# Context tiles transposed by DMA between the heads' own transfers, in a fused Perceiver layer

## The diff under test

In the queue's program six transposes by DMA (high and low part of batches 1, 2 and 3) are put between a head's `turn_hi` and `turn_lo`, at heads 12, 13, 28, 29, 44 and 45. The twelve groups of TensorE transposes and VectorE copies go, with their waits; the scores of a batch's first head and the denominator column wait for the transfers in their place. Each transfer moves a whole part, 128 x 2048 f16.

```diff
-        TURNS = (12, 13, 14, 15, 25, 27, 29, 31, 41, 43, 45, 47)
+        TURNS = {12: (1, 0), 13: (1, 1), 28: (2, 0), 29: (2, 1), 44: (3, 0), 45: (3, 1)}
...
+            def turn_context(b, part):
+
+                sp.wait_ge(S(("c_cast", "c_sub")[part]), 4 * b)
+                if part == 0 and b == 3:
+
+                    sp.wait_ge(S("o_mm"), H)
+                sp.dma_start_transpose(c_of(b, 2 + part), c_of(b, part).rearrange("p t d -> p (t d)")).then_inc(S(("turned_hi", "turned_lo")[part]), 16)
+
...
             for i in range(NHEADS):
                 turn_hi(i)
+                if i in TURNS:
+                    turn_context(*TURNS[i])
                 turn_lo(i)
                 if i in LOADS:
                     load_weights(LOADS.index(i))
...
-                    act.wait_ge(S("turn_mm"), 4 * b - 1)
+                    act.wait_ge(S("turned_hi"), 16 * b)
...
-            def turned_out(n, bank):
-
-                b, part, t0 = 1 + n // 4, 2 + n % 2, n // 2 % 2 * 8
-                dve.wait_ge(S("turn_mm"), n + 1)
-                V.tensor_copy(c_of(b, part)[:, t0:t0 + 8, :].rearrange("p t d -> p (t d)"),
-                              ps[:, bank, :].bitcast(F16)).then_inc(S("turned"), 1)
...
-            def turn_tiles(n, bank):
-
-                b, part, half = 1 + n // 4, n % 2, n // 2 % 2
-                t0 = 8 * half
-                if part == 0:
-                    pe.wait_ge(S("c_cast"), 4 * (b - 1) + 2 * half + 2)
-                else:
-                    pe.wait_ge(S("c_sub"), 4 * (b - 1) + 2 * half + 2)
-                for t in range(8):
-                    last = T.transpose(ps[:, bank, :].bitcast(F16)[:, t * P:(t + 1) * P],
-                                       c_of(b, part)[:, t0 + t, :], ident16[:, :])
-                last.then_inc(S("turn_mm"), 1)
...
-                    pe.wait_ge(S("turned"), 4 * b)
+                    pe.wait_ge(S("turned_hi"), 16 * b)
+                    pe.wait_ge(S("turned_lo"), 16 * b)
...
-                elif i in TURNS:
-                    pe.wait_ge(S("y_acc"), i - 4)
-                    turn_tiles(TURNS.index(i), spare_bank(i))
```

More of the change, by code:

```diff
@@ L1133, in _ @@
                     query_both(i + 4, spare_bank(i))
-                elif i in TURNS:
-                    turned_out(TURNS.index(i), spare_bank(i))
                 elif i == 50:
@@ L1516, in _ @@
                         pe.wait_ge(S("ql_ready"), i + 5)
-                    elif i in TURNS:
-                        pe.wait_ge(S("turned"), TURNS.index(i) + 1)
                     elif i == 50:
```

## The program it belongs to

```python
# x (4,128,128), context (4,2048,128): 4 batches, 16 heads of 64; 64 (batch, head) pairs in all
q, k, v = to_heads(xn @ Wq), to_heads(cn @ Wk), to_heads(cn @ Wv)   # xn, cn: layer norms of x, context
k, v = concatenate(null_k, k), concatenate(null_v, v)               # 2049 keys
sim = einsum('bhid,bhjd->bhij', q * scale, k)
attn = softmax(where(mask, sim, -max))
out = einsum('bhij,bhjd->bhid', attn, v)                            # merged over heads, @ Wo, layer norm
x = x + _ln(out @ Wo)
x = x + small_attention(layernorm(x))       # causal, squared scores
x = x + expert_ffn(layernorm(x))            # 8 experts, gelu
```

## Where the time went without the edit

| | before |
|---|---|
| median of 3 runs | 456.46 us |
| the profiled execution's own time | 455.88 us |
| its span | 454.1 us |
| TensorE (PE) busy | 423.2 us (93%) |
| VectorE (DVE) busy | 385.2 us (85%) |
| ScalarE (ACT) busy | 339.5 us (75%) |
| GpSimd (POOL) busy | 325.7 us (72%) |
| DMA queue q1, share of 16 engines | 95.1%, 76.87 MB |
| transposes by DMA | 64 of `ph`, 64 of `pl`; 5.0 and 4.9 us to landing |
| context tiles transposed on PE, line 1392 | 96, from 100.0 to 300.0 us |
| their copies by DVE, line 883 | 12, 675 ns each |

### Its profile

The page is one execution under the profiler, slowest core; times in us unless marked ns, Lnnn a source line. Parts: engine busy times, 40 slices in busy tenths (PEclk is TensorE's granted clock), DMA queues, the critical chain, the costliest instruction groups (busy, mean ns, idle before and its releaser), DMA issues.

```text
span 454.1 us, 11872 instructions
## 1 busy us (share of the span) xinstructions
PE 423.2 (93%) x4747; PEld 317.6 (70%) x4747; DVE 385.2 (85%) x887; ACT 339.5 (75%) x432; POOL 325.7 (72%) x196
## 2 busy tenths in 40 slices
PE   5898999999999999999999999999999999987564
PEld 4754776677777777777776777777767677786454
DVE  5887899889888999998889899989787998875753
ACT  2778757997787899887688997798877877794342
POOL 1545677767778977777889987768979999994210
PEclk9999999999999999999999999999999999999788
DMA  8919989999999999999999999999999999992000
GB/s 270 379 38 160 190 176 186 179 164 170 187 181 185 189 181 195 178 209 177 203 188 205 211 179 203 201 204 209 185 193 219 196 192 179 199 197 39 2 2 23
DMA packets 276751, 79.72 MB, mean 176 GB/s; under 512 B 267431, under 2 KB 274392, under 8 KB 276312
## 3 DMA queue, kind: packets, MB, share of 16 engines
q1 hardware_dynamic: 274696, 76.87, 95.1%
q10 hardware_dynamic: 2000, 2.10, 1.5%
HBM read 11.58 MB, written 0.26 MB: 26 GB/s over the span
## 4 chain that ended last, share of the span: by engine, by line
PE 51%; DMA 20%; DVE 15%; ACT 7%; issue 5%; POOL 2%; SPq 1%; ACTq 0%; DVEq 0%
PE ps L1294 49%; DMA ring<-pl 13%; DVE mx L898 4%; DMA ring<-ph 4%; ACT pw L530 3%; POOL pl L367 2%; DMA cs<-in_Wkv 2%; ACT ph L539 2%; DMA cs<-in_w 1%; PE ps L1392 1%; DVE ql L1018 1%; DVE y L932 1%; DVE ql L1003 1%; DVE cs L1046 1%; DVE absorb L748 1%
## 5 line engine op out<-in xcount | busy, mean ns | idle before, releaser
L367 POOL TENSOR_TENSOR pl<-pw,ph 128x1024 f16<-128x1024 f32 x128 | 272.5, 2150 | 77.2 <-ACT ph L539 49.6
L1294 PE MATMUL ps<-ring,cs 128*128 128x128 f16 x3072 | 182.7, 219 | 1.3 <-ACT wvo L520 0.7
L530 ACT ACTIVATE pw<-ps,negm 128x1024 f32<-128x1024 f32 x128 | 135.5, 1109 | 61.7 <-DVE negm L902 61.6
L1294 PEld LDWEIGHTS ps<-ring,cs 128*128 128x128 f16 x3072 | 176.8, 98 | 4.1 <-ACT wvo L520 1.5
L898 DVE TENSOR_REDUCE mx<-ps 128x1 f32<-128x1024 f32 x128 | 154.3, 1221 | 21.3 <-PE ps L1294 18.4
L1294 PE MATMUL ps<-cs,qh 128*128 128x512 f16 x512 | 142.0, 379 | 0.7 <-ACT pw L530 0.6
L539 ACT ACTIVATE ph<-pw 128x1024 f16<-128x1024 f32 x128 | 128.1, 1054 | 8.9 <-DMA ring<-ph 8.8
L1294 PEld LDWEIGHTS ps<-cs,qh 128*128 128x128 f16 x512 | 47.7, 98 | 50.9 <-issue 4.8
L1294 PE MATMUL ps<-cs,ql 128*128 128x512 f16 x256 | 76.1, 379 | 0.0
L1294 PEld LDWEIGHTS ps<-cs,ql 128*128 128x128 f16 x256 | 25.1, 98 | 30.2
L1294 PEld LDWEIGHTS ps<-wvo,osb 128*128 128x128 f32 x128 | 23.4, 190 | 15.9 <-DVE osb L917 8.5
(11 more groups left out here) (215 smaller groups left out, 379.3 us busy)
## 6 DMA issues: line engine op xcount, KB each, us to landing
cx<-in_ctx SPq DMA_DIRECT2D x3, 1024.0 KB, 13.0
cx<-in_w SPq DMA_DIRECT2D x8, 256.0 KB, 3.2
cs<-in_w SPq DMA_DIRECT2D x8, 256.0 KB, 3.4
cx<-in_ctx SPq DMA_DIRECT2D x2, 512.0 KB, 7.4
cs<-in_Wkv ACTq DMA_DIRECT2D x2, 512.0 KB, 8.9
ring<-ph SPq DMA_TRANSPOSE x64, 5.0
ring<-pl SPq DMA_TRANSPOSE x64, 4.9
cs<-in_Wo ACTq DMA_DIRECT2D x1, 512.0 KB, 12.5
```

Source lines behind the costliest of these rows:

```text
L367: G.tensor_tensor(pl[:, i % 2, keys], pw[:, unit % 4, :], ph[:, i % 2, keys], ALU.subtract).then_inc(S("pl_ready"), 1)
L530: A.activation(pw[:, unit % 4, :], region(unit), ACT.Exp, bias=negm[:, i:i + 1]).then_inc(S("p32_ready"), 1)
L1294: return T.matmul(o, a, b_, start=start, stop=stop, **k)
```

## A guess before measuring

TensorE was taken to bound the kernel up to about 216 us, then a GpSimd-DMA loop to 345 us with TensorE nearly full. Sum: 456.5 - 4.2 (gain) + 2.5 (loop delay), about 454.8 us; range 450.5 to 460.5 us.

## Timing with the edit

Run time went up by 3.2%.

| | before | after |
|---|---|---|
| median, same chip | 456.74 us (455.74 to 457.35, 4 runs) | 471.64 us (469.69 to 472.68, 4 runs) |
| ratio | | 1.0323, 95% interval 1.0282 to 1.0365 |
| the profiled execution's own time | 455.88 us | 472.68 us |
| its span | 454.1 us | 470.9 us |
| PE busy | 423.2 us | 425.5 us |

The queue moved 3.15 MB more, which is six times 0.52 MB. PE lost 96 transposes and was still busy for longer.

A forecast was written before the change was run, and what follows sets the result against it.

The forecast's parts named there:

- That part of a transfer hides in the queue's waits: Sync queue, heads 28, 29, 44, 45: waits for GpSimd (1.4 us per head) and ScalarE hide part of each added transfer.
- The delay put at 0.5 to 1.3 us: Loop of transfers: each of four transfers at heads 28, 29, 44, 45 delays it so much, 2 to 5 us in all.
- 1.8 us of DMA time per transfer at 290 GB/s: Sync queue: each added 0.52 MB transfer takes 1.8 us of DMA time at the 290 GB/s the queue reaches.
- That the pair for batch 1, at heads 12 and 13, meets slack: Heads 12 and 13: a head's low part lands some 6 us before TensorE asks for it, leaving slack.
- The gain: TensorE loses 5.4 us of transposes and about 0.5 us of waits; 4.2 us counted, eight of twelve groups before 216 us.
- The loop itself: From 216 to 345 us: GpSimd subtracts the low part, DMA transposes it, landing frees the buffer for the head after next.
- the case in which nothing hides: Four transfers of batches 2 and 3 each cost the loop 2 us or more, TensorE idles for low parts: 460.3 us.

## Looking back

### Why the prediction was wrong

Forecast were 454.8 us, with 450.5 to 460.5 us as the range; measured were 471.64 us against 456.74 us before.

**The main cause.** The sync queue, which transposes two tiles per head by DMA, had no room left from about 170 us on, and the four added transfers that fell there held the whole loop of heads up. With all six put so early, on old data, that nothing waited for them, the kernel took 467.52 us; without them, and without TensorE's transposes, it took 454.49 us. That is 13.0 us (12.3 us by the ratios to runs of the kernel before). In the profiles, from the first exponential of one head to that of another, the early pair for batch 1 cost nothing: heads 0 to 16 took 100.0 us with and without it. The pair for batch 2 cost 7.3 us from head 16 to 32, the pair for batch 3 6.7 us from there to head 62. So the price is about 13.0 / 4 = 3.3 us for each transfer on the full queue, and none on the queue that still had gaps. Those gaps were 8.9 us from 100 to 137 us in the kernel before; from 170 to 350 us its issues are at most 0.10 us apart.

In the 250 us from 100 to 350 us the queue moved, in the kernel before, the changed one, the one with early transfers and the one with none (packets, MB, share):

```profile
q1 hardware_dynamic: 181617, 47.73, 112.1%
```

```profile
q1 hardware_dynamic: 183225, 48.00, 112.4%
```

```profile
q1 hardware_dynamic: 185998, 48.70, 113.1%
```

```profile
q1 hardware_dynamic: 183815, 48.28, 112.2%
```

In these four the rate stays within about 2%, at 191 to 195 GB/s: what is added comes out mostly as time. It is no fixed rate of the queue, as with plain copies in place of the six transposes it was 50.01 MB, 200 GB/s.

**The account.** The turning taken off TensorE (PE) and VectorE gave 2.4 us (454.49 against 456.88 us). The six transfers cost 13.0 us. What is left of the change, 471.64 - 467.52 = 4.1 us, is what their late place adds: TensorE stood 12.7 us in all at the first scores of batches 1 to 3, and its granted clock fell to 1.2 GHz behind the first of these waits. Most of it is the pair for batch 1, with which heads 0 to 16 took 106.2 us in place of 100.0; part is caught up later. Moving the transfers ahead of the head's high part cut TensorE's waits to 4.4 us and heads 0 to 16 to 101.2 us, and the time by only 1.2 us (470.45 us), as the full queue took most of it back behind head 16. Filling the waits with small products raised the mean clock from 0.964 to 0.982 and gave 469.83 us, within the spread; what the clock alone costs is not shown. The waits were the most visible thing in the trace, and not the main cause.

**That part of a transfer hides in the queue's waits: this step failed.** The profile books to the queue waits of 1.4 us per head for GpSimd's low part and more for ScalarE's high part, and they were read as idle time. The queue's timeline in the kernel before shows the opposite (start us, us, what):

```profile
286.76 1.39 SPq L288 DMA_TRANSPOSE ring<-pl  x1
288.25 3.58 SPq L284 DMA_TRANSPOSE ring<-ph  x1
291.87 3.07 SPq L288 DMA_TRANSPOSE ring<-pl  x1
294.99 0.58 SPq L304 DMA_DIRECT2D cs<-in_w  x1
295.67 2.97 SPq L284 DMA_TRANSPOSE ring<-ph  x1
298.68 2.12 SPq L288 DMA_TRANSPOSE ring<-pl  x1
300.90 2.44 SPq L284 DMA_TRANSPOSE ring<-ph  x1
```

Gaps between one issue and the next are 0.04 to 0.10 us. An issue may itself be held up by what is under way, so its length is not all work of the sync engine, but it is not held up by missing data. ScalarE's high parts show this:

```profile
283.52 2.00 ACT L539 ACTIVATE ph<-pw 128x1024 f16<-128x1024 f32 x2 [0.57 <-DMA ring<-ph]
289.53 2.00 ACT L539 ACTIVATE ph<-pw 128x1024 f16<-128x1024 f32 x2
```

Counted head by head, the high part that the queue took at 288.25 us is the first of these, complete since 285.5 us. The second was complete at 291.5 us, inside that issue, but the queue took it only at 295.67 us. In this stretch every part had been ready for 2 to 5 us when the queue came to it; the booked waits are for parts of a later head that were finished while an issue was under way. There was nothing to hide in. The delay put at 0.5 to 1.3 us for each of the four transfers of batches 2 and 3 was about 3.3 us.

**1.8 us of DMA time per transfer at 290 GB/s: mis-sized.** 290 GB/s is a peak of single slices. At the mean of 193 GB/s, 0.52 MB are 2.7 us and four are 10.9 us; 13.0 us were measured, and what the rest is was not split. The Trainium skill, "Advanced Engine Details and Errata", section "X-Bar Transpose (TRN2)", holds that transposing DMAs are as fast as regular ones, with 350 to 400 GB/s to be expected. Here plain copies of the same six tiles took 461.80 us and transposes 467.52 us, and over those 250 us the queue's mean was 191 to 195 GB/s, so in this kernel a transpose is the dearer of the two.

**That the pair for batch 1, at heads 12 and 13, meets slack: right for the queue, wrong as a free pass.** Put early, it cost nothing. In the changed kernel it cost 6.2 us by head 16. Its low part came 3.5 us late for head 16, since the queue is some two heads behind TensorE: it was issued at 121.55 us and landed at 127.0 us, and head 16's scores were due at about 124 us; then the clock was low. The prediction asked when a head's own parts are wanted, and never when the new ones are.

**The gain: right in place, a little too large.** Of the 5.4 us of TensorE's transposes and 0.5 us of waits, 4.2 us were counted, for the eight groups ahead of 216 us. With the turning left out, heads 0 to 16 took 1.8 us less, heads 16 to 32 another 1.8 us, and heads 32 to 62 no less, as forecast. The medians give 2.4 us. In the one profile of each, head 0 starts 1.7 us later without the turning; whether the runs without a profile have that too is not shown.

**The loop itself was seen rightly.** That the landing of `pl`, GpSimd's next `pl` and its transfer close a loop near the limit was in the text, and the case in which nothing hides was named as the way to slower. It was priced at 2 us for each of four transfers where 3.3 us were measured, with no wait at the batch's first head, and came to 460.3 us.

### What to carry to other kernels

Before work is moved to a DMA queue, look at the gaps between its issues, stage by stage. Where there are gaps, a transfer can be free if it is early enough; where there are none, price it at the queue's mean rate over that stage or more, and give nothing back for waits that the profile books. Ask as well when the moved result is wanted, counted from when the in-order queue gets to it. When a wait stands out in the trace, remove it alone (old data, issued early) before it is called the cause: here it was worth about 4 of 15 us.

### What the runs showed that was not expected

- On the same six places, 0.52 MB as transposes cost 13.0 us in all, half of the columns as transposes 8.3 us, and 0.52 MB as plain copies 7.3 us. In the profiles the first two of the six were free each time: heads 0 to 16 took 100.0 us in all three.
- A plain copy held the queue 0.54 us itself, and the transposing transfer issued right behind it took 3.5 to 4.3 us, against 2.0 to 2.7 us for the same heads without any added transfer.
- TensorE's granted clock was at 0.50 for 6.8 us, from 126.2 us on; it fell near the end of a stand of 3.5 us. With the stand filled by small products, heads 0 to 16 took 104.1 us in place of 106.2, but the median of the whole fell by 1.8 us only, within the spread.
